# A graph layer on one core: register loads without a range test, and a first stage in another order

## What was changed

It does two things. First, the load at line 1439 gets an argument by which no range test is emitted for its eight values. Second, the first stage is put in another order: TensorE runs all steps of the support products, and then places all eleven batches; ScalarE pays batches 0, 1 and 2 in steps 6, 9 and 12 of its loop and the other eight behind it; the ring of early batches has three places and the payload ring of group 0 is 24 columns long; VectorE ranks group 1 in one stretch behind batch 2, with `count_up(1)` and `turn_map(1)` in steps 11 and 13 of TensorE's loop.

```diff
+    EARLY_PAID = (6, 9, 12)
+    RANK_1 = (11, 13)
-    KR = (16, 14, 14, 14)
+    KR = (24, 14, 14, 14)
+    EARLY_RING = KH * KB // KE
...
-            at = b % 2 * KE if b < EARLY else (b - EARLY) % KH * KB
+            at = b % EARLY_RING * KE if b < EARLY else (b - EARLY) % KH * KB
...
-            for i in range(max(PAIRS + 2, EARLY)):
+            for i in range(PAIRS + 2):
                 if i < PAIRS:
                     normalise(i)
                 if 1 <= i <= PAIRS:
                     copy_T(i - 1)
-                if 2 <= i < PAIRS + 2:
+                if i >= 2:
                     copy_support(i - 2)
-                if i < EARLY:
-                    pay(i)
+                if i in EARLY_PAID:
+                    pay(EARLY_PAID.index(i))
+            for b in range(len(EARLY_PAID), EARLY):
+                pay(b)
...
-            for i in range(max(PAIRS + 1, EARLY + 1)):
+            for i in range(PAIRS + 1):
                 if i < PAIRS:
                     transpose_x(i)
-                if 1 <= i <= PAIRS:
+                if i >= 1:
                     support(i - 1)
-                if 1 <= i <= EARLY:
-                    for j in range(batches[i - 1].n):
-                        place(i - 1, j)
                 if i == 1:
                     turn_map(0)
-                if i == 6:
+                if i == RANK_1[0]:
                     count_up(1)
-                if i == 9:
+                if i == RANK_1[1]:
                     turn_map(1)
+            for b in range(EARLY):
+                for j in range(batches[b].n):
+                    place(b, j)
...
-                ring = 2 if b < EARLY else KH
+                ring = EARLY_RING if b < EARLY else KH
...
-                if b == 2:
+                if b == EARLY_RING - 1:
                     rank_mask(1)
-                if b == 3:
                     rank_scan(1)
                     rank_count(1)
-                if b == 5:
                     rank_base(1)
-                if b == 6:
                     rank_select(1)
-                if b == 7:
                     rank_reduce(1)
                     rank_slot(1)
-                if b == 9:
                     take_map(1)
...
-                    chunk_tile[0:1, u * GU:(u + 1) * GU], engines=(mybir.EngineType.DVE,), min_val=0, max_val=T - 1)
+                    chunk_tile[0:1, u * GU:(u + 1) * GU], engines=(mybir.EngineType.DVE,), min_val=0, max_val=T - 1,
+                    skip_runtime_bounds_check_because="a count, and take_map clamps it to T - 1")
```

More of the change, by code:

```diff
@@ L60, in gps_layer_program @@
     assert sum(GC) == C and P * T == N and P * C == E and T % GB == 0 and T % 2 and NBLK % 4 == 0
-    assert 2 * KE <= KH * KB and all(n % GU == 0 for n in GN) and 2 * NMAX <= 512
+    assert EARLY_RING * KE <= KR[0] and all(n % GU == 0 for n in GN) and 2 * NMAX <= 512
     def group_of(u):
```

## The program it belongs to

```python
xn = layernorm(x)
x  = x + segment_sum((xn @ W)[src] * edge_weight, dst) + linear_attention(xn)   # 53125 edges
x  = x + moe_ffn(layernorm(x))                                                  # 8 experts, top 2
```

## Baseline

| | |
|---|---|
| Median of three runs | 1489.75 us |
| Profiled execution | 1494.06 us, its span 1492.3 us |
| Busy: TensorE / VectorE / ScalarE / GpSimd | 1175.4 / 760.8 / 569.4 / 679.6 us |
| First stage, first gather issued | 141.91 us |
| Turns, first to last register load | 141.7 to 929.5 us |
| Largest entries in the chain of waits | TensorE 52%, VectorE 25%, issue 12%, VectorE's queue 6% |

### Profiler output for the unedited kernel

How to read it: one execution, slowest core, us unless ns; L and a number is a source line. 1 busy time by engine, 2 the same in 40 slices (tenths; PEclk the granted TensorE clock), 3 DMA queues, 4 the chain that set the end, 5 groups by cost and what they waited for, 6 DMA issues and landing times.

```text
span 1492.3 us, 19915 instructions
## 1 busy us (share of the span) xinstructions
PE 1175.4 (79%) x4902; PEld 902.3 (60%) x4903; DVE 760.8 (51%) x1416; ACT 569.4 (38%) x1634; POOL 679.6 (46%) x774
## 2 busy tenths in 40 slices
PE   0667867775776788977976766657999999999996
PEld 0556655554554566755754544655777777777775
DVE  7564677767667676675446664863222222122221
ACT  0445668545766476774323322111112111111121
POOL 0001776476675676666765344033333333433332
PEclk9988888978899999998988978558999999999998
DMA  5012332432336232335372434540212212112121
GB/s 142 1 35 72 105 105 83 59 106 86 88 93 81 85 107 87 92 84 88 105 263 72 139 104 61 177 171 15 36 29 34 34 29 35 32 32 35 30 33 21
DMA packets 46805, 115.18 MB, mean 77 GB/s; under 512 B 11588, under 2 KB 20152, under 8 KB 46603
## 3 DMA queue, kind: packets, MB, share of 16 engines
q0 software_dynamic: 35328, 81.83, 24.2%
q1 hardware_dynamic: 10690, 30.73, 6.1%
q10 hardware_dynamic: 710, 1.75, 0.5%
HBM read 97.20 MB, written 17.07 MB: 77 GB/s over the span
## 4 chain that ended last, share of the span: by engine, by line
PE 52%; DVE 25%; issue 12%; DVEq 6%; DMA 2%; POOL 2%; ACT 1%; POOLq 0%; SPq 0%; ACTq 0%
PE ps L1106 17%; PE ps L1121 10%; DVE state L1519 9%; PE ps L919 7%; PE ps L884 6%; DVEq L1439 5%; DVE arena L1324 4%; PE ps L1114 2%; PE ps L925 2%; DVE arena L1188 2%; PE ps L868 1%; PE ps L1068 1%; PE ps L982 1%; DVE arena L1322 1%; PE ps L1098 1%
## 5 line engine op out<-in xcount | busy, mean ns | idle before, releaser
L565 POOL DMA_INDIRECT state<-support_table,work x512 | 489.7, 957 | 429.3 <-PE ps L919 156.1
L919 PE MATMUL ps<-state 128*125 128x256 f32 x1024 | 333.2, 433 | 139.5 <-DVE state L1519 122.1
L919 PEld LDWEIGHTS ps<-state 128*125 128x125 f32 x1024 | 200.2, 211 | 230.3 <-issue 149.8
L1519 DVE TENSOR_TENSOR state<-state,ps 125x256 f32 x512 | 213.6, 417 | 159.8 <-PE ps L919 71.9
L1106 PE MATMUL ps<-arena,work 128*128 x896 | 269.5, 454 | 1.0 <-ACT work L627 0.7
L884 PE MATMUL ps<-arena 125*128 125x272 f32 (+3 forms) x850 | 247.0, 416 | 2.4 <-DVE arena L1324 2.4
L667 ACT ACTIVATE arena<-arena 125x136 f32<-125x136 f32 (+3 forms) x425 | 159.6, 392 | 222.2 <-DVE arena L1324 221.7
L686 ACT ACTIVATE state<-state,work 128x125 f32<-128x125 f32 x512 | 163.5, 386 | 159.9 <-DVE state L1376 159.9
L1106 PEld LDWEIGHTS ps<-arena,work 128*128 128x128 f32 x896 | 166.7, 191 | 79.5 <-issue 3.9
L884 PEld LDWEIGHTS ps<-arena 125*128 125x128 f32 x850 | 176.0, 210 | 35.8 <-DVE arena L1322 2.8
L1618 DVE TENSOR_TENSOR work<-ps,work 128x682 f32<-128x682 f32 x56 | 48.6, 868 | 284.3 <-ACT work L803 284.3
(11 more groups left out here) (210 smaller groups left out, 1007.1 us busy)
## 6 DMA issues: line engine op xcount, KB each, us to landing
arena<-in_w_up SPq DMA_DIRECT2D x32, 341.0 KB, 7.3
state<-support_table,work POOLq DMA_INDIRECT x512, 2.8
arena<-in_w_down SPq DMA_DIRECT2D x16, 384.0 KB, 8.6
support_table<-state SPq DMA_DIRECT2D x5, 560.0 KB
x_out<-state SPq DMA_DIRECT2D x1, 2800.0 KB
norm_table<-state SPq DMA_DIRECT2D x5, 560.0 KB
state<-in_x SPq DMA_DIRECT2D x3, 560.0 KB
state<-in_x ACTq DMA_DIRECT2D x2, 560.0 KB
```

Source lines behind the costliest of these rows:

```text
L565: pool.indirect_dma_start(out=gbuf[:, n % RG, :], out_offset=None, in_=support_table, in_offset=bass.IndirectOffsetOnAxis(ap=gidx[:, n:n + ...
L919: pe.matmul(slot_ps(n), onehot[:, n % RG, :], gbuf[:, n % RG, :], start=True, stop=True)\
L1519: v.tensor_tensor(a, a, slot_ps(n), ALU.add).then_inc(chunk_added, 1)
```

## Measured

The kernel now needs 10.6% less time.

The changed kernel takes 1333.59 us (median of four runs, 1332.51 to 1334.08) against 1490.07 us (1489.19 to 1493.63) for the kernel before in the same session: a ratio of 0.8945, 95% interval 0.8929 to 0.8961, 156.5 us less. The profiled execution took 1334.08 us, its span 1332.3, which is 160.0 less than the span before (that one lay 4 us above its median).

The account below looks back on a forecast made before the run. No engine was full: waits bound the kernel, VectorE's tests in about 42 of 64 turns, TensorE in the rest, and a three-engine first stage. Savings 32 + 108 = 140 us from 1489.75 gave 1349.8, range 1324 to 1390.

Parts of the forecast that it names:

- All of it comes off: Rival: no turn late on TensorE, first stage starts at full speed; 36 + 121 = 157 us saved, 1333; chance 0.14.
- I take **108**, about the middle: Turns: saving from dropping the register tests, taken between 92 and 121 us.
- The low end: Turns: only the 42 turns whose chain of waits runs through VectorE's tests save, 42 x 2.2 = 92 us.
- ledger of two clocks: Turns: VectorE's clock, 2.2 us shorter per turn, against GpSimd's, 10.03 us per eight gathers; 121 us saved.
- the 4 us: Turns: time taken behind the next turn's first gather for landing, matmul and add, before a turn can end.
- VectorE decides: Turn 13: VectorE's clock gives its start at 138.0 us, later than the 134.4 the gathers allow.
- about equal: Turn 29: VectorE's clock gives 296.5 us, gathers allow 294.9 and 2 more; 61 us saved.
- The last 13 turns: Turns 51 to 63: long, so gathers are ahead again and all tests save, 13 x 2.2 = 28.6 us.
- The allowance of 4 us for a slow start of TensorE: First stage: 4 us taken off the 36 saved for a slow start, leaving 32.
- the 36: First stage: the new order brings the first gather to 106 us, 36 us earlier, before any allowance.
- The slower rival: Turns: TensorE stays at its half clock level, +135 against -32 us, 1593; chance 0.02.
- the 4.7 of the ledger: Turns: two long gathers, of 2.90 and 3.74 us, add 4.7 us to the gathers' clock.

Follow-up runs that it names:

- Run 3: The kernel before, with the range test of only four of each turn's eight tile numbers kept: 1418.23 us, ratio 0.9525.
- run 8: The changed kernel without the test on one of the two expert numbers TensorE loads per block, in 55 blocks: 1334.69 us, ratio 0.8955.

## Review

### Why the prediction was right, and where it missed

The forecast was 1349.8 us, 16 above the result, which lies within the range. The direction, the two parts and their mechanisms held. The rival "All of it comes off", with its 1333, is what happened, and it had been given a chance of 0.14 against 0.60 for the forecast. The low end of the range allowed 9 us for tests lengthened by hitches of the code fetch; no run shows such a thing (the 512 comparisons took 183 to 216 ns each).

*Where the tests were.* Right: all 64 turns carried them, and of the 141 us 139.7 left VectorE's queue: from the load to a turn's first instruction it took 189.7 us in sum before and 50.0 after (0.7 in the median turn, as forecast).

*The step that failed: "I take **108**, about the middle".* The ends were 92 and 121, and it was 121.8. The low end counted the turns in which the chain of waits runs through the tests, 42, and let only those save. The chain names one engine at each moment; it doesn't say that a turn which it crosses on TensorE would not have been shorter too. Run 3 measured that: from eight tests to four, 72 us came off where 70 left the queue. Its turns show it one by one: in the kernel before the chain runs through line 1439 at the head of 42 turns and not at that of 22, and between loads the 22 became shorter by 1.16 us on average, the others by 1.12, where four tests are 1.10. The earlier trace rows had told it: a longest wait of 2.9 us, no longer than load and tests. Where in those 22 turns another engine waited for VectorE is not shown. A ledger of two clocks with that row for it, against a count of chain turns with one busy turn for it, should have had the sum, and not a mean of the two.

*The next bound.* Right: it is GpSimd's gathers, as the ledger said, and the table above shows its own times to be close: 51 x 10.03 + 4.7 = 516.3 us for the first gather of turn 51, measured 518.2. At turn 51 the ledger has 520.3 against 520.8, by some luck: its gathers are 1.9 us early, since GpSimd's pause for `decode(1)` stood nowhere in the sum, and the 4 us that it took from a turn's first gather to the turn were 2.5 there. At 13, 29 and 46 it is too early, by 3.9, 11.3 and 6.0; the 4 us were 6.5, 9.7 and 7.9. "VectorE decides" at turn 13 held in part, by way of that pause; "about equal" at turn 29 did not, since GpSimd made no other stop. The short early turns came as forecast (8.0 us for turns 13, 15 and 18, 8 to 8.5 forecast).

*Turns 46 to 50.* Forecast 10.0 us each. VectorE's took 9.31, 8.70, 8.70, 9.78 and 8.16; GpSimd's 40 gathers took 50.0, 10.0 per turn. VectorE entered the stretch 7.9 us behind the gathers and left it 2.5 behind, then waited. The pace was right, the claim about single turns was not: the distance between two engines is a store that a short stretch may empty.

*The last 13 turns.* For their 28.6 us, 29.9 came off from the start of turn 51 to the last load, which is twelve turns or 26.4 us of tests, and 2.2 behind it. So they gave some 3 us more than their tests; TensorE's higher granted clock may be the cause, but no run isolates it.

*First stage.* In us, forecast and measured: batches done 49.0, 49.27; counts done 58.2, 58.4; count of group 1 arrives 66.2, 63.68; ranking done 79.3, 76.93; batches done 102.9, 100.5; first gather 106, 105.75. Two errors cancel, by luck. A support step takes 2.16 us, not 2.35 (and ten of 2.35 are 23.5, not the 24 of the sum), and a payment adds 4.0 - 2.16 = 1.8, not 2.1, which makes the count 2.5 earlier. From the last batch to the gather it takes 5.25 us, not 3: 3.19 until TensorE has placed the columns and summed the router's weights, 2.1 for the decode. The allowance of 4 us for a slow start of TensorE was wrong: the half-speed steps were only the first ones, which the 36 already held.

*The slower rival* needed TensorE to fall to its lower level as the turns got shorter. The opposite came: 0.87 to 0.94. In the rows of none, four, eight and sixteen tests TensorE was busy for 0.82, 0.79, 0.75 and 0.70 of the stretch, at a granted clock of 0.94, 0.90, 0.87 and 0.80: the less it waited, the higher the clock. The Trainium skill, "TensorE: Matmul & The Clock Gate", "Part 1: The HAM clock gate", ties the lower clock to an idle engine; these four rows agree in direction.

*Gathers and VectorE's port.* The row of the long gather repeats after the change. GpSimd, and VectorE beside it:

```profile
203.52 0.95 POOL L568 DMA_INDIRECT state<-support_table,work  x1 [0.30 <-issue]
204.77 2.74 POOL L568 DMA_INDIRECT state<-support_table,work  x1 [0.30 <-issue]
```

```profile
203.56 3.13 DVE L1224 TENSOR_TENSOR arena<-arena 125x2850 f32<-125x2850 f32 x1
```

The gather that began 1.2 us into VectorE's long operation on two SBUF inputs ended 0.8 us after it, and took 2.74 us instead of 0.95; the one that had begun 0.04 us before it was not held. The other long one, 3.78 us, lies likewise over line 1224 in the next ranking. The median of all 512 is 0.946 us, as before: a few us in the sum, as the 4.7 of the ledger had it, and no cost for the denser queue.

### What to carry to other kernels

The share of an engine in the chain of waits is not what its removal gives: write a clock for each engine (its work per turn, summed) and let the slowest decide at each mark; where that sum and a count of chain turns disagree, look whether the other engine's waits are ever longer than the work removed. After a cut, look at the fixed gap of the engine that is next (here 0.30 us between gathers): idle time that equals the gap is no slack, so the engine is full at a busy share of 0.75. And of an early piece of work that is moved into a loop, ask who needs it: the payments were moved ahead for a ring that, with three places, did not hold VectorE even without them, and they made the first gather 4.6 us later.

### What the runs showed of the hardware that I had not expected

- A register load on VectorE costs by its numbers: 0.60 us for eight, 1.10 us for sixteen, so 0.063 us for each further one between these two sizes. Joining loads gives little.
- A range test on a register costs 0.275 us each where VectorE is the bound (72 us for a nominal 70 in run 3), and nothing where TensorE's queue runs ahead (run 8).
- 0.11 us of GpSimd work between two gathers, with a wait for it, costs 0.08 us, since it falls into the gap of 0.30.
- TensorE's busy time for the same matmuls went from 554 to 664 us as VectorE's tests went from none to sixteen per turn, at a granted clock from 0.94 to 0.80. An added wait on another engine may so cost more than its length (164 us for 141); how much of that the clock makes was not isolated.
